# A graph network of four layers: edges sorted on chip by their destination's block of 128 nodes before the edge MLP

**Trace summary.** One profiled execution on the slowest core, in us unless ns is written; L12 is line 12 of the kernel. 1 busy time (PEld: TensorE's weight loads), 2 busy tenths in 40 slices (PEclk: granted clock), 3 DMA queues, 4 the chain that ended last, 5 costly groups with the idle time before them and its releaser, 6 DMA issues. The chain is left out here.

```text
span 1310.7 us, 16697 instructions
## 1 busy us (share of the span) xinstructions
PE 1069.4 (82%) x5289; PEld 873.6 (67%) x5289; DVE 935.6 (71%) x1704; ACT 640.1 (49%) x969; POOL 394.2 (30%) x333
## 2 busy tenths in 40 slices
PE   4949966799977976988876976488899899898864
PEld 3727745688866755867764755477777777777653
DVE  3648869888855659647854554389889988988656
ACT  4433330344423525644732523376777677675651
POOL 0027740355400000000000001566676666663010
PEclk8979985699988979999987978699999999998996
DMA  5092010244420042010032012632232232231000
GB/s 171 33 388 73 3 50 16 73 128 128 120 80 1 1 149 77 1 33 1 1 137 86 4 49 88 200 106 78 83 96 80 83 94 82 86 88 33 23 2 32
DMA packets 42471, 99.95 MB, mean 76 GB/s; under 512 B 14016, under 2 KB 14016, under 8 KB 41792
## 3 DMA queue, kind: packets, MB, share of 16 engines
q0 software_dynamic: 17408, 50.61, 13.3%
q1 hardware_dynamic: 22912, 44.66, 9.7%
q10 hardware_dynamic: 2112, 4.19, 0.9%
HBM read 86.87 MB, written 12.58 MB: 76 GB/s over the span
## 5 line engine op out<-in xcount | busy, mean ns | idle before, releaser
L1451 POOL DMA_INDIRECT g<-xa_dram,src_i x64 | 85.5, 1335 | 564.4 <-POOLq L65 456.3
L182 PE MATMUL ps<-parts 128*128 128x512 f32 x792 | 199.3, 414 | 40.9 <-DVE parts L169 39.9
L182 PEld LDWEIGHTS ps<-parts 128*128 128x128 f32 x792 | 158.3, 202 | 81.6 <-DVE parts L169 27.9
L139 PE MATMUL ps<-W2h,hh 128*128 128x512 f32 x256 | 104.4, 408 | 34.0 <-DVE hl L1495 34.0
L451 POOL DMA_INDIRECT wA<-v_dram,dst_i x64 | 71.5, 1117 | 111.8 <-DVE xT L536 96.2
L139 PE MATMUL ps<-W2l,hh 128*128 128x512 f32 x256 | 101.1, 395 | 0.0
L139 PE MATMUL ps<-W2h,hl 128*128 128x512 f32 x256 | 101.0, 394 | 0.0
L1582 PE MATMUL ps<-oh,mh 128*128 128x512 f32 x256 | 99.9, 390 | 1.1 <-DVE ml L1514 1.1
L1582 PE MATMUL ps<-oh,ml 128*128 128x512 f32 x256 | 99.6, 389 | 0.0
L837 POOL DMA_INDIRECT sg<-s_dram,pair_i x64 | 64.6, 1009 | 106.7 <-DMA s_dram<-wB 87.5
L1537 ACT ACTIVATE q<-wB 128x1024 f32<-128x1024 f32 x32 | 34.0, 1062 | 121.1 <-DVE wB L1503 121.1
(11 more groups left out here) (304 smaller groups left out, 2580.6 us busy)
## 6 DMA issues: line engine op xcount, KB each, us to landing
s_dram<-wB SPq DMA_DIRECT2D x4, 2048.0 KB, 6.9
wB<-in_L_gnn_W_dram SPq DMA_DIRECT2D x4, 2048.0 KB, 12.6
wA<-in_L_gnn_W_dram SPq DMA_DIRECT2D x3, 2048.0 KB, 9.1
wB<-in_L_gnn_W_dram SPq DMA_DIRECT2D x1, 4096.0 KB, 14.9
ea<-in_edge_attr_dram SPq DMA_DIRECT2D x1, 2048.0 KB, 11.0
wA<-in_L_gnn_Wfc_dram SPq DMA_DIRECT2D x1, 2048.0 KB, 19.6
wA<-in_L_gnn_Wq_dram ACTq DMA_DIRECT2D x1, 1024.0 KB, 5.7
wA<-in_L_gnn_Wk_dram ACTq DMA_DIRECT2D x1, 1024.0 KB, 11.1
```

The costliest lines, as they stand in the source:

```text
L139: m = pe.matmul(out, lhsT, rhs, start=(k == 0), stop=(k == len(pairs) - 1))
L182: m = pe.matmul(self.ps[:, bank + n, :], a[:, i % 2, 0, cols], b[:, i % 2, 1, :], start=first and j == 0, stop=last and j == 2)
L1451: pool.indirect_dma_start(g[:, b % 2, u, k, :], None, dram, Offset(ap=idx[:, tile:tile + 1], axis=0)).then_inc(s_g[((b % 2) * B + u) * 2 + ...
```

**Timings so far.**

| what | value |
|---|---|
| median of 3 runs | 1313.34 us (1312.3 to 1314.32) |
| span of the profiled execution | 1310.7 us, 16697 instructions |
| busy share: TensorE, VectorE, ScalarE, GpSimd | 82%, 71%, 49%, 30% |
| `edge_sums` | 82 to 186 us |
| first graph attention (`gat`, g1) | 477 to 565 us, GpSimd idle |
| `edge_mlp_nodes` | 778 to 812 us |
| `edge_mlp` | 812 to 1240 us |
| gather of a node row tile in the edge MLP (128x512) | 1335 and 1318 ns each, with 0.30 us ahead of each; 0.94 us where nothing disturbs it |
| 128x512 destination one-hot there | 1227 ns mean, 481 ns median |
| gather in `edge_sums` | 1009 ns, with 0.30 us ahead |
| transpose of edge features in `edge_sums` | one a tile of 1.27 us |
| from 869 to 1238 us | TensorE busy 336.50 us, VectorE 327.30, GpSimd 214.28 |

**Reference program.**

```
def _L3_gnn_ref(x, edge_index, edge_attr, W1, b1, W2, b2, W3, b3, W4, b4, gamma, beta):
    ...
    src, dst = (edge_index[0], edge_index[1])
    edge_feat = jnp.concatenate([x[src], x[dst], edge_attr], axis=-1)
    h = mish(edge_feat @ W1 + b1)
    messages = mish(h @ W2 + b2)
    agg = jax.ops.segment_sum(messages, dst, num_segments=x.shape[0])
    u = mish(jnp.concatenate([x, agg], axis=-1) @ W3 + b3)
    out = u @ W4 + b4
    y = x + out
    ...
```

**Modification.** Before the loop of `edge_sums`, masks, triangular matmuls and small VectorE operations give each edge a slot, in order of its destination's block of 128 nodes, each block padded to whole tiles of 128: 68 tiles (`ST`) instead of 64. A buffer in device memory, of 8704 rows of 66 values (64 features, source, destination), is filled with blanks. In the first graph attention GpSimd scatters the edges there in 64 indirect DMAs, and the sorted edges are read back. The edge features are split and transposed in `edge_mlp_nodes` and no longer in `edge_sums`. In the edge MLP the sum takes a one-hot of 128 edges by the 128 nodes of the tile's block as the stationary operand and the messages as the moving one, in two matmuls of 512 columns a tile, into the bank of the block, whose number TensorE reads from SBUF. The aggregate then stands untransposed, and `edge_mlp_out` copies and transposes it. Blank edges have a local destination that no column matches.

```diff
@@ -807,30 +809,38 @@
...
-    ea = cx.sb("ea", [P, ET, EA], F32, tmp)
+    ea = cx.ea
...
     @block.sync
     def _(sp):
...
         sp.dma_start(st["bias"][:], io["edge_attr_8"].rearrange("(p t) h -> p t h", p=P)).then_inc(st["s_bias"], 16)
+        sp.wait_ge(sem["blank"], 2)
+        sp.dma_start(st["edge_dram"].rearrange("(t p) f -> p t f", p=P),
...
         for s in st["s_st"]:
             pool.wait_ge(s, 16 * NT // 2)
         for t in range(ET):
...
         dve.wait_ge(sem["ea"], 16)
         with dve.Fori(0, ET // U) as i:
             for u in range(U):
...
     @block.tensor
     def _(pe):
+        order_tensor(pe, cx, order)
...
-        pe.sem_inc(sem["eaT"], 2)
         pe.sem_inc(sem["used"], R)
         with pe.Fori(0, ET // U) as i:
             for u in range(U):
                 pe.wait_ge(sem["lo"], i * U + (u + 1))
-                pe.wait_ge(sem["eaT"], i * U + (u + 1))
-                pe.transpose(ps[:, 5 + u % 2, 0:P], ea_hl[:, u % R].rearrange("p k f -> p (k f)").bitcast(F32),
-                             cx.ident[:]).then_inc(sem["tr"], 1)
                 pe.matmul(ps[:, 4, :], ea_hl[:, u % R].rearrange("p k f -> p (k f)"), oh_d[:, u % R, :],
                           start=False, stop=False)
...
+def order_pool(pool, o):
+    pool.iota(o.first_i[:], pattern=[[P, ST]], base=0, channel_multiplier=0).then_inc(o.sem["iota"], 1)
+    pool.memset(o.tri_f[:], 1.0).then_inc(o.sem["fill"], 1)
+    pool.wait_ge(o.sem["fill"], 1)
+    pool.affine_select(out=o.tri_f[:], in_=o.tri_f[:], compare_op=ALU.is_gt, fill=0.0, base=0,
+                       pattern=[[1, P]], channel_multiplier=-1).then_inc(o.sem["tri"], 1)
+def order_vector(dve, cx, o):
+    s, ps = o.sem, cx.ps
+    dve.memset(o.ones[:], 1.0)
+    dve.tensor_scalar(o.blk[:], cx.dst_i[:], 7, None, ALU.logical_shift_right).then_inc(s["blk"], 1)
+    dve.wait_ge(s["blk"], 1)
+    for b in range(NT):
+        dve.tensor_scalar(o.mask[:, b, :], o.blk[:], float(b), None, ALU.is_equal).then_inc(s["mask"], 1)
+    dve.wait_ge(s["iota"], 1)
+    dve.tensor_copy(o.first[:], o.first_i[:]).then_inc(s["consts"], 1)
...
+    dve.wait_ge(s["count"], 1)
+    dve.tensor_copy(o.per_tile[:].rearrange("p h c -> p (h c)"), ps[:, 7, 0:2 * P]).then_inc(s["per_tile"], 1)
+    dve.wait_ge(s["rank"], 1)
+    dve.tensor_scalar(o.total[:], ps[:, 7, 2 * P:2 * P + NT], float(P - 1), None, ALU.add).then_inc(s["total"], 1)
+    dve.memset(o.base[:, 0:1], 0.0).then_inc(s["base"], 1)
+    dve.wait_ge(s["total"], 1)
+    dve.tensor_scalar(o.pad[:], o.total[:], 7, 7, ALU.logical_shift_right, ALU.logical_shift_left).then_inc(s["pad"], 1)
+    dve.wait_ge(s["pad"], 1)
+    for b in range(1, NT):
+        dve.wait_ge(s["base"], b)
+        dve.tensor_tensor(o.base[:, b:b + 1], o.base[:, b - 1:b], o.pad[:, b - 1:b], ALU.add).then_inc(s["base"], 1)
+    dve.wait_ge(s["base"], NT)
+    for b in range(NT):
+        dve.scalar_tensor_tensor(out=o.slot_b[:, b, :], in0=ps[:, 7, b * ET:(b + 1) * ET], scalar=o.base[:, b:b + 1],
+                                 in1=o.mask[:, b, :], op0=ALU.add, op1=ALU.mult).then_inc(s["slot_b"], 1)
+    dve.tensor_scalar(o.tile_f[:, 0, :], o.first[:], o.base[:, 1:2], None, ALU.is_ge).then_inc(s["tile"], 1)
+    dve.wait_ge(s["slot_b"], NT)
+    dve.tensor_reduce(o.slot[:], o.slot_b[:].rearrange("p b t -> p t b"), AX.X, ALU.add).then_inc(s["slot"], 1)
+    for b in range(2, NT):
+        dve.wait_ge(s["tile"], b - 1)
+        dve.scalar_tensor_tensor(out=o.tile_f[:, b - 1, :], in0=o.first[:], scalar=o.base[:, b:b + 1],
+                                 in1=o.tile_f[:, b - 2, :], op0=ALU.is_ge, op1=ALU.add).then_inc(s["tile"], 1)
+    dve.wait_ge(s["slot"], 1)
+    dve.tensor_copy(cx.slot_i[:], o.slot[:])
+    dve.wait_ge(s["tile"], NT - 1)
+    dve.tensor_copy(cx.tile_block[:], o.tile_f[:, NT - 2, :])
+    dve.tensor_scalar(cx.tile_node[:], o.tile_f[:, NT - 2, :], float(P), None, ALU.mult)
...
+def order_tensor(pe, cx, o):
+    s, ps = o.sem, cx.ps
+    mask = o.mask[:].rearrange("p b t -> p (b t)")
+    pe.wait_ge(s["mask"], NT)
+    for h in range(2):
+        m = pe.matmul(ps[:, 7, h * P:(h + 1) * P], mask[:, h * P:(h + 1) * P], o.ones[:], start=True, stop=True)
+    m.then_inc(s["count"], 1)
+    pe.wait_ge(s["consts"], 6)
+    pe.wait_ge(s["per_tile"], 1)
+    pe.matmul(ps[:, 7, 0:2 * P], o.tri[:], mask, start=True, stop=False)
+    for h in range(2):
+        pe.matmul(ps[:, 7, h * P:(h + 1) * P], o.per_tile[:, h, :], o.pre[:, 0:P], start=False, stop=False)
+        m = pe.matmul(ps[:, 7, 2 * P + 2 * h:2 * P + 2 * h + 2], o.per_tile[:, h, :], o.pre[:, P:P + 2],
+                      start=False, stop=(h == 1))
+    m.then_inc(s["rank"], 1)
...
+            sp.wait_ge(st["s_scatter"], 16 * ET)
+            sp.dma_start(cx.ea[:], st["edge_dram"].rearrange("(t p) f -> p t f", p=P)).then_inc(st["s_sorted"], 16)
+    if x_in is not None:
+        @block.gpsimd
+        def _(pool):
+            pool.wait_ge(st["s_blank"], 16)
+            for t in range(ET):
+                pool.indirect_dma_start(st["edge_dram"], Offset(ap=cx.slot_i[:, t:t + 1], axis=0), cx.ea[:, t, :], None
+                                        ).then_inc(st["s_scatter"], 16)
...
+    @block.gpsimd
+    def _(pool):
+        pool.wait_ge(st["s_sorted"], 16)
+        pool.tensor_copy(cx.src_e[:], cx.ea[:, :, EA])
+        pool.tensor_scalar(cx.dst_e[:], cx.ea[:, :, EA + 1], 0.0, None, ALU.max)
+        pool.tensor_tensor(cx.dst_local[:], cx.ea[:, :, EA + 1], cx.tile_node[:], ALU.subtract)
+        for i in range(NT):
+            tiles = slice(i * Q, (i + 1) * Q)
+            pool.wait_ge(sem["hi"], i + 1)
+            pool.tensor_tensor(ea_hl[:, tiles, 1, :], cx.ea[:, tiles, 0:EA], ea_hl[:, tiles, 0, :].bitcast(F32),
+                               ALU.subtract).then_inc(sem["lo"], 1)
...
+        for g in range(1, G, 2):
+            dve.wait_ge(sem["ea_tr"], g + 1)
+            dve.tensor_copy(cx.eaT[:, g * C:(g + 1) * C], ps[:, 4 + g % 4, :]).then_inc(sem["eaT"], 1)
...
-        split.scalar(act, 0, 2 * CT)
+        split.scalar(act, 0, 4)
+        act.wait_ge(st["s_sorted"], 16)
+        for i in range(NT):
+            tiles = slice(i * Q, (i + 1) * Q)
+            act.activation(ea_hl[:, tiles, 0, :], cx.ea[:, tiles, 0:EA], ACT.Copy).then_inc(sem["hi"], 1)
+            split.scalar(act, 4 + i, 5 + i)
+        for g in range(0, G, 2):
+            act.wait_ge(sem["ea_tr"], g + 1)
+            act.activation(cx.eaT[:, g * C:(g + 1) * C], ps[:, 4 + g % 4, :], ACT.Copy).then_inc(sem["eaT_act"], 1)
...
+        for g in range(G):
+            if g < NT:
+                pe.wait_ge(sem["out"], g + 1)
+            elif g % 2:
+                pe.wait_ge(sem["eaT"], (g - NT) // 2 + 1)
+            else:
+                pe.wait_ge(sem["eaT_act"], (g - NT) // 2 + 1)
+            pe.wait_ge(sem["lo"], (4 * g + 3) // Q + 1)
+            for u in range(4):
+                t = pe.transpose(ps[:, 4 + g % 4, u * P:(u + 1) * P],
+                                 ea_hl[:, 4 * g + u].rearrange("p k f -> p (k f)").bitcast(F32), cx.ident[:])
+            t.then_inc(sem["ea_tr"], 1)
...
-    NB = ET // B
+    NB = ST // B
...
-    g = cx.sb("g", [P, 2, B, 2, C], F32, tmp)
+    g = cx.ea[:].rearrange("p t f -> p (t f)")[:, 0:8 * C].rearrange("p (r u k c) -> p r u k c", r=2, u=B, k=2)
...
-    oh = cx.sb("oh3", [P, 2, B, N], F32R, tmp)
+    oh = cx.sb("oh3", [P, 2, B, P], F32R, tmp)
...
-                for k, (dram, idx) in enumerate(((st["xa_dram"], cx.src_i), (st["xb_dram"], cx.dst_i))):
+                for k, (dram, idx) in enumerate(((st["xa_dram"], cx.src_e), (st["xb_dram"], cx.dst_e))):
                     tile = b * B + u
                     pool.indirect_dma_start(g[:, b % 2, u, k, :], None, dram,
                                             Offset(ap=idx[:, tile:tile + 1], axis=0)
...
                 dve.wait_ge(sem["sum"], at(1, 1))
                 for u in range(B):
-                    dve.tensor_scalar(oh[:, r, u, :], cx.iota_h[:], cx.dst_f[:, bass.ds(at(B, u), 1)],
+                    dve.tensor_scalar(oh[:, r, u, :], cx.iota_h[:, 0:P], cx.dst_local[:, bass.ds(at(B, u), 1)],
                                       None, ALU.is_equal).then_inc(sem["oh"], 1)
...
                 pe.wait_ge(sem["ml"], at(1, 0))
                 pe.wait_ge(sem["oh"], at(B, 0))
                 for u in range(B):
-                    for c in range(CT):
-                        for a in (mh, ml):
-                            m = pe.matmul(ps[:, 4 + c, :], a[:, 1 - r, u, c * P:(c + 1) * P], oh[:, 1 - r, u, :],
-                                          start=False, stop=False)
+                    of = pe.value_load(cx.tile_block[0:1, bass.ds(at(B, u - B), 1)], min_val=0, max_val=NT - 1)
+                    for a in (mh, ml):
+                        m = pe.matmul(ps[:, bass.ds(of + 4, 1), :].rearrange("p o c -> p (o c)"), oh[:, 1 - r, u, :],
```

(113 more changed lines are left out.)

**After the run.** The edit hardly moved the run time (+0.45%).

The new kernel takes 1319.38 us (median of 6 runs, 1316.63 to 1323.62) against 1313.38 us for the kernel before (6 runs): a ratio of 1.0045, with a 95% interval of 1.0029 to 1.006. The profiled execution has a span of 1317.5 us against 1310.7 us.

A forecast was written before the change was run, and what follows sets the result against it. Prediction: two rings without the sum bind the edge MLP, GpSimd's (11.2 us) and that of `second`, b2, one-hots and h. It set -17 us there against +15 elsewhere and predicted 1309 us, range 1284 to 1334.

The forecast's parts named there:

- 17 us saved and 15 us paid: Forecast totals: edge MLP 13 us saved plus 4 in the last rounds; edge_sums, scatters, edge_mlp_nodes and aggregate together +15.
- GpSimd's ring: Edge MLP round: gathers and adds some 8.8 us, then `pre` with handovers 2.4 us, 11.2 us in all.
- TensorE's 87 us would not come back: Edge MLP: 2.7 us a round freed on TensorE, 87 over 32 rounds, but it already waits for VectorE's low part of h.
- the round falls to about 10.9 us: Edge MLP: round from about 12.0 to about 10.9 us; 34 rounds take 371 us against 384, 13 saved.
- The case that the prediction held against itself: Gathers keep their contended pace, round stays at 11.4 us, load and scatters cost 10 us more: about 1332 us.
- the last rounds would give 4 us more: End of the edge MLP, where the sum stands alone: 4 us saved beyond the 13 from shorter rounds.
- the one-hots shrink to a quarter: VectorE in the edge MLP round: one-hots that took 1.91 us shrink to a quarter of their columns.
- the preparation in `edge_mlp_nodes` costs 6 us: `edge_mlp_nodes`: 68 transposes and their copies stand behind the product, +6 us.
- `edge_sums` would lose 2 us: `edge_sums`: blank-strided load and sorting chain delay the loop by about 10 us; 64 transposes leaving it give -8.
- 4 us for the scatters: First graph attention: 64 scatters take 83 us in a phase of 88; contention and the last landing may add 4.
- 3 for the aggregate's transposes: After the edge MLP's sum: copying and transposing the aggregate, +3 us.

**Why the prediction was wrong in its direction.**

It forecast 1309 us, faster by 4; the kernel became slower by 6.0 us (1319.38 against 1313.38), inside the stated range of 1284 to 1334. Its own terms, 17 us saved and 15 us paid, give faster by 2, about 1311 us; nothing stands for the other 2.

**The main cause of the outcome.** The change takes 12 of 16 matmuls of 512 columns from the sum of every round, some 87 us of TensorE's time over 32 rounds, but those matmuls do not set the round (one pass of two tiles through the pipeline). It is set by VectorE, which works or stands blocked for about 11 of 12 us and waits 0.95 us for the product with W2, which itself waits for VectorE's low part of h; and after the change by GpSimd's ring (gathers, adds, the product that uses them, next gathers) as well. With 12 of the 16 matmuls left out of the old kernel and nothing else changed, the round fell only from 12.09 to 11.91 us on average and the kernel to 1307.93 us. Between 900 and 1150 us it was 12.15 against 12.19 us. TensorE's granted clock was lower there, 0.93 against 1.00, but a round at 1.00 took 12.18 us as well. The whole change brought the average round to 11.16 us, 0.93 less, and the padding of the sorted blocks added two rounds of 11.16 us. So the phase of the edge MLP won 4.6 us (428.4 to 423.8), while the preparation of the edge features in the phase ahead of it cost 10.6 us (33.9 to 44.5). With the two extra rounds left out the new kernel took 1296.34 us, 23.0 less: without the padding the change would have been a gain of 17 us.

**Where the saved matmul time went.** Before, as after, VectorE makes one pass over all its operations a round, and one or more of them stand blocked while GpSimd adds its two gathered rows (2 x 1.29 us). Freeing TensorE alone moved the adds so that they blocked another operation for longer (the low part of the messages, 3.83 instead of 1.23 us). Narrowing the one-hots alone left them waiting for the same adds (1.26 us each on average, against 0.28 undisturbed), and the round at 12.03 us. The new kernel, with both, has 0.39 us less of one-hot work and 0.58 us less of block a round. Taking GpSimd's adds out of the new kernel brought the round from 11.16 to 10.25 us and the kernel to 1280.81 us: the adds hold it now. Whether they do so more through GpSimd's ring or through the block of VectorE stays open, as that run removed both. Why the two halves gain so little singly and more in the new kernel is read from where the adds fall in the traces; no run held that place fixed, and none put both halves into the old kernel, so the alignment as the reason is argued, not shown.

Point by point:

- *That TensorE's 87 us would not come back, because it already waits for VectorE at the head of the rounds:* right in the main: with 4 of the 16 matmuls in the old kernel the phase of the edge MLP took 423.2 instead of 428.4 us.
- *That GpSimd's ring of four gathers, two adds and the following product binds at about 11.2 us:* right for the new kernel, whose round is 11.16 us with a wait of GpSimd of 2.5 us each time. The sum behind it was loose: four gathers of 1.65 us and two adds of 1.3 make 9.2 us and not the 8.8 written; the trace has 8.65, as the first gather has no issue gap of its own.
- *That the round falls to about 10.9 us:* this is the step that failed, and the largest single miss. It is below the prediction's own ring of 11.2 us, and no term says why. The gathers did not get much shorter: 1.31 us each on average in the loop, against 1.36 before. Over 34 rounds the missing 0.26 us are 8.8 us, which alone turns the forecast sum from faster by 2 into slower by 7. The case that the prediction held against itself came closer, a round of 11.4 us, but with costs that it set too high.
- *That the last rounds would give 4 us more:* wrong. From the last gather to the end of the phase it took 56.0 us before and 56.1 after.
- *That the one-hots shrink to a quarter:* mis-sized. Undisturbed they go from 0.48 to 0.28 us, and in the loop from 1.30 to 0.81 us on average, since most of their time is the block. The 1.91 us that the prediction read for the two is that of a short round; every other round had 3.14 us.
- *That the preparation in `edge_mlp_nodes` costs 6 us:* mis-sized, 10.6. The prediction counted the 68 transposes and not that GpSimd's four subtractions of 2.4 us, which make the low parts of the edge features, would block VectorE's splits for the node products (2.8 instead of 0.69 us at most). Without those subtractions the phase took 37.4 us, so they cost 7.1 and the rest 3.5.
- *That `edge_sums` would lose 2 us:* wrong by 8.5 in the other direction. The later load costs 5 us and not 10, since its landing took 15.8 instead of 11.0 us and hid the sorting chain, and the loop without the transposes is 10.9 us shorter, not 8. No run left single parts of this phase out.
- *4 us for the scatters and 3 for the aggregate's transposes:* the first phase that holds the scatters grew by 4.1 us, the last by 1.1.

All preparation and aftermath together were forecast at +15 us and came to +11.4 (the table of phases without the edge MLP, the unexplained 2.5 us at the start among them). The errors there nearly cancelled, 8.5 us too much for `edge_sums` against 4.6 too little for `edge_mlp_nodes`, which is luck. The edge MLP was forecast at -17 and gave -4.6. That difference is the miss: 8.8 us for the round and 4 for the last rounds.

The Trainium skill, "SBUF — State Buffer", section "Who interferes with whom", says that VectorE and GpSimd share a pair of SBUF ports as an exclusive lock, and that a VectorE instruction with two SBUF inputs contends with a GpSimd instruction that reads SBUF. The traces agree: the low part of the messages, with two SBUF inputs, took 3.83 us across two GpSimd adds (in the old kernel with 4 of the 16 matmuls) against 1.23 alone, and the splits of the node products 2.8 against 0.69, back at 0.69 us once GpSimd's subtractions were gone. The one-hots, which read one SBUF tensor and a column of scalars, stood blocked beside the adds as well, in the new kernel 0.81 us each on average against 0.28 without the adds.

**What to carry to other kernels.**

Before a change takes work from the busiest engine, follow the rings of a round that do not contain that work, and take the longest of them as the floor of the forecast; do not write a number below it without a term that says why. Where VectorE and GpSimd both work on SBUF in a tight pipeline, count a GpSimd operation as VectorE time too: here, shortening something else mostly moved the block to another VectorE instruction instead of removing it. Padding to whole tiles is paid in full rounds: here 4 tiles took 23 of the 27.8 us that the shorter rounds brought the phase (428.4 to 400.6 us without the padding).

**What the runs showed of the hardware that was not expected.**

- One VectorE operation can stand blocked through two GpSimd operations in a row: 3.83 us for a 1.23 us operation, with adds of 1.30 us each that followed one another at once. Its record begins 0.19 us ahead of theirs (1000.38 and 1000.57) and ends 1.09 us behind them.
- Where TensorE reads a bank number from SBUF ahead of the sum's matmuls, the trace shows a short gap: the second tile's two matmuls start 0.25 and 0.33 us after the one before instead of 0.23 (those at 1003.30, 1003.55 and 1003.88), and the wait of the weight loads put down to issue there is 10.3 us over 30 rounds, 0.34 us a round. No run left the read out.
- 64 scatters of 264-byte rows from GpSimd cost it 1037 ns each, and the phase of a graph attention in which they ran beside VectorE's work grew by only 4.1 us; of VectorE's busy time there, 60.35 became 60.50 us.
- A load of 2 MB that writes pieces of 256 bytes landed after 15.8 us instead of 11.0 for the contiguous one.
- In the old kernel with 4 of the 16 matmuls, where TensorE idles about 2.2 us a round ahead of the product with W2, the granted clock was 0.93 on average between 900 and 1150 us, with stretches at 1.2 GHz; in the kernels before and after it was 1.00 (2.4 GHz) there.
